# Landmark attention: operands formed as landmarks times weights, images overlapped, and the adds of the low-rank stage reordered

## The diff under test

**L2A.** q and k are no longer formed. Only the normalised, transposed tokens are kept (XT, for all images). DVE sums XT over the segments, once 96x2048 for an image instead of twice (`segments`); `landmarks` multiplies the sums with the weights (N=16); `operands` spreads them into BQ and BK; `blocks` forms kernel2's scores and multiplies BQ and BK with the turned weights (GQ, GK, new DMA load `wT`), so that the scores are GQ times XT with 192 instead of 96 channels to contract (`scores`). The loops over images are written out, and iteration i works on the tail of image i (scores, probabilities, kernel3 times v) and the front of image i+1 together. V, k3, k3T, the statistics and S3 have two buffers; the ring has three banks. POOL now normalises images 1 to 7 (`normalise`, eight instructions each) beside its two adds; its copies of q and BK are gone. Image 0 is normalised on DVE.

**L2B.** The last product swaps its operands, so that the result comes out turned (M2T).

**L2C.** Scores are XT times GK (128x192, K=2x96), the projection weights are multiplied with M2T first (`weights`), so the product 96x512 with M2, its copies and the copies of q and operands disappear. Scores of image b+1 are issued before the products of image b. The softmax multiplication moves from DVE to POOL, the add becomes four of 384 columns, and all copies of k1T go to ACT.

**L2F.** Image 0 is normalised on DVE instead of POOL. DVE's adds of image b-1 are split: the first two now stand before the expert sum of image b, the last two where they all stood.

In the diff, `full` waits until a ring bank is filled and `used` until it is emptied; `pos` waits on a positive value.

```diff
--- before.py
+++ after.py
@@ -1749,235 +1749,410 @@
 NGRP = B * G
 
 
-def landmark_scores(nc, X, QT, BKall, K2, T3, cst, w):
-
-
-    J, NB = 4 + 8 + T, 4
+def landmark_scores(nc, X, XT, GK, K2, T3, cst, w):
+
...
+        uses = []
+        for i in range(-1, B):
+            front = i + 1 < B
+            if front:
+                uses += [(i + 1, "turn", n, ("scalar", "vector")[n % 2]) for n in range(4)]
+            if i >= 0:
+                uses += [(i, "k3", n, ("vector", "scalar")[n % 2]) for n in range(4)]
+            if front:
+                uses += [(i + 1, "V", 0, "scalar"), (i + 1, "lm", 0, "vector"), (i + 1, "V", 1, "vector"), (i + 1, "S2", 0, "vector"),
+                         (i + 1, "GQ", 0, "scalar"), (i + 1, "GK", 0, "scalar"), (i + 1, "V", 2, "scalar"), (i + 1, "V", 3, "vector")]
...
+            def normalise(b):
+                pool.wait_ge(s_rs, b + 1)
+                pool.wait_ge(filled, index[b - 1, "turn", 3] + 1)
+                pool.sem_inc(s_pw, 1)
+                for t in range(T):
+                    i = nc.gpsimd.tensor_scalar(tok[:, t, :], X[:, b * T + t, :], mv[b % 2][:, t, 0:1], rstd[b % 2][:, t:t + 1],
+                                                ALU.subtract, ALU.mult)
+                i.then_inc(s_tok, 1)
...
+            pool.wait_ge(s_w, 96)
+            normalise(1)
+            for b in range(B):
+                if b + 2 < B:
+                    normalise(b + 2)
+                xb = X[:, b * T:(b + 1) * T, :]
+                used(pool, b, "V", 2)
...
+            def landmarks(b):
+                o = bank(b, "lm", 0)
+                pe.wait_ge(s_xm, b + 1)
+                for c in range(2):
+                    for g in range(G):
+                        for k in range(G):
+                            mm = nc.tensor.matmul(o[0:CG, (2 * c + g) * LM:(2 * c + g + 1) * LM],
+                                                  wt[:, k, c * C + g * CG:c * C + (g + 1) * CG], xm[:, k, :], start=(k == 0), stop=(k == 1))
...
+            def blocks(b):
+                o = bank(b, "S2", 0)
+                used(pe, b, "lm", 0)
+                for g in range(G):
+                    mm = nc.tensor.matmul(o[0:CG, g * CG:(g + 1) * CG], blk[0][:, g, :], blk[1][:, g, :], start=True, stop=True)
+                mm.then_inc(filled, 1)
+                for c, kind in ((0, "GQ"), (1, "GK")):
+                    o = bank(b, kind, 0)
+                    for k in range(G):
+                        for g in range(G):
+                            mm = nc.tensor.matmul(o[0:CG, k * C + g * CG:k * C + (g + 1) * CG], wT[:, 1 - c, g, k * CG:(k + 1) * CG],
+                                                  blk[c][:, g, :], start=True, stop=True)
...
+            def scores(b, g):
+                if g == 0:
+                    used(pe, b, "GQ", 0)
+                pos(pe, s_e3, 2 * (b - 1) + g + 1)
+                for f in range(2):
                     for k in range(G):
-                        mm = nc.tensor.matmul(bank(n)[:, 0:C], norm.xnT[:, k, t * P:(t + 1) * P], wt[:, k, 2 * C:3 * C],
+                        mm = nc.tensor.matmul(S3[:, g, f, :], GQ[:, k, g * CG:(g + 1) * CG], XT[:, b * G + k, f * 512:(f + 1) * 512],
                                               start=(k == 0), stop=(k == 1))
...
+            for i in range(-1, B):
+                tail, front = i >= 0, i + 1 < B
+                if tail:
+                    scores(i, 0)
+                    scores(i, 1)
+                if front:
+                    turn(i + 1)
+                if tail:
+                    turn_probs(i, 0)
+                    turn_probs(i, 1)
+                    weighted(i, 0)
+                if front:
+                    values(i + 1, 0)
+                    landmarks(i + 1)
+                    values(i + 1, 1)
+                if tail:
+                    weighted(i, 1)
+                if front:
+                    blocks(i + 1)
+                    values(i + 1, 2)
+                    values(i + 1, 3)
...
+            for i in range(-1, B):
+                tail, front = i >= 0, i + 1 < B
+                if tail:
+                    stats(i + 2)
+                    maxima(i, 0)
+                    inverse(i + 2)
+                    maxima(i, 1)
+                if front:
+                    turned(i + 1, 1)
+                    turned(i + 1, 3)
+                if tail:
+                    probs_copy(i, 0)
+                    probs_copy(i, 1)
+                if front:
+                    segments(i + 1)
+                if tail:
+                    inverse3(i, 0)
+                    inverse3(i, 1)
+                    divided(i, 0)
+                if front:
+                    operands(i + 1)
+                    values(i + 1, 1)
+                if tail:
+                    divided(i, 1)
+                if front:
+                    kernel2(i + 1)
+                    values(i + 1, 3)
+                    kernel2_done(i + 1)
...
-                product(6, c, VT, T3)
+                product(6, c, T3, VT)
...
+            def scores(b):
+                for n in range(SC):
...
+                            mm = nc.tensor.matmul(score[:, n, q * C:(q + 1) * C], XT[:, G * b + k, t * P:(t + 1) * P], GK[:, b, k, :],
+                                                  start=(k == 0), stop=(k == 1))
+                    mm.then_inc(s_sc, 1)
+
+            def weights(b):
+                pos(pe, s_add, 4 * b)
+                for k in range(G):
+                    mm = nc.tensor.matmul(outs[0:CG, 0, k * C:(k + 1) * C], M2T[:, G * b + k, :], wp[:, k, :], start=True, stop=True)
+                mm.then_inc(s_mw, 1)
...
+            def products(b):
+                for n in range(4):
+                    if n == 0:
+                        pe.wait_ge(s_mc, b + 1)
+                    pos(pe, s_add, 4 * b + n - 1)
+                    pe.wait_ge(s_tc, 4 * b + 2 * (n // 2) + 2)
...
+            scores(0)
+            pe.wait_ge(s_w, 16)
+            for b in range(B):
+                weights(b)
+                turn(b)
+                if b + 1 < B:
+                    scores(b + 1)
+                products(b)
...
+        @block.gpsimd
+        def _(pool):
+            for b in range(B):
+                for n in range(SC):
+                    pool.wait_ge(s_sm, 2 * (SC * b + n) + 2)
+                    pool.sem_inc(s_pw, 1)
+                    e = heads(E_[b % 2][:, n, :])
+                    nc.gpsimd.tensor_tensor(e, e, sm[:, n, :].to_broadcast([P, 24, LM]), ALU.mult).then_inc(s_k1, 1)
 
...
+            shift(0)
+            for n in range(SC):
+                sums(0, n)
+            for b in range(B):
+                if b + 1 < B:
+                    shift(b + 1)
...
+                    add(b, n)
+                    if b + 1 < B:
+                        sums(b + 1, n)
...
-            def add(b):
-                for n in range(4):
-                    f, j = n % 2, n // 2
+            def add(b, j):
+                for n in range(2 * j, 2 * j + 2):
+                    f = n % 2
...
                 mean_var(b + 3)
+                if b > 0:
+                    add(b - 1, 0)
                 done(10)
...
                 if b > 0:
-                    add(b - 1)
+                    add(b - 1, 1)
...
+                if b == 0:
+                    dve.wait_ge(s_rs, 1)
+                    for t in range(T):
+                        i = V.tensor_scalar(tok[:, t, :], X[:, t, :], mv[0][:, t, 0:1], rstd[0][:, t:t + 1], ALU.subtract, ALU.mult)
+                    i.then_inc(s_tok, 1)
```

More of the change, by code:

```diff
@@ new lines, in landmark_scores, with used, full, pos @@
+        index = {u[:3]: n for n, u in enumerate(uses)}
+        count = [sum(v[3] == u[3] for v in uses[:n + 1]) for n, u in enumerate(uses)]
+        def used(eng, b, kind, n):
+            at = index[b, kind, n]
+            eng.wait_ge(emptied[uses[at][3]], count[at])
+        def full(eng, b, kind, n):
+            at = index[b, kind, n]
+            eng.wait_ge(filled, at + 1)
+            return ring[:, at % NR, :]
+        def pos(eng, s, v):
+            if v > 0:
+                eng.wait_ge(s, v)
@@ L2075, in _ @@
                 act.wait_ge(s_pe, ITER * 24 + PRE + c + 1)
[L2076 removed]
+                nc.scalar.copy(chunk(M2T, c), out(6, c)).then_inc(s_a, 1)
         @block.vector
```

561 lines of the change are left out of this document (297 added, 264 removed).

## What the kernel has to compute

```
xn = layernorm(x);  q, k, v = split(xn @ w_qkv)
q_l, k_l = mean of q and of k over each of 16 segments of 64 tokens
kernel1 = softmax(q @ k_l.T * s);  kernel2 = softmax(q_l @ k_l.T * s);  kernel3 = softmax(q_l @ k.T * s)
x += (kernel1 @ iterative_inv(kernel2) @ (kernel3 @ v)) @ w_proj + b_proj
```

## Baseline

| | us |
|---|---|
| median of 3 runs (lowest, highest) | 6582.5 (6576.26, 6593.51) |
| the profiled execution's own time | 6597.88 |
| its span, first to last instruction | 6596.1 |
| L2A, from its first DMA issue to that of L2B | 456.6 |
| L2B | 118.3 |
| L2C | 226.4 |
| L2F, to the first DMA issue of the next stage | 142.8 |

### Its profile

One profiled execution on the slowest core, in us unless ns is written; L12 is line 12 of the kernel. 1 busy time (PEld: TensorE's weight loads), 2 busy tenths in 40 slices (PEclk: granted clock), 3 DMA queues, 4 the chain that ended last, 5 costly groups with the idle time before them and its releaser, 6 DMA issues. The chain is left out here.

```text
span 6596.1 us, 127972 instructions
## 1 busy us (share of the span) xinstructions
PE 5722.5 (87%) x43948; PEld 3138.6 (48%) x43948; DVE 3495.8 (53%) x5124; ACT 2486.4 (38%) x3342; POOL 2522.8 (38%) x2425
## 2 busy tenths in 40 slices
PE   8579999999977987668668879999999996789996
PEld 6553333333353335447544733333333335778885
DVE  4247777777745974443545346666666653531212
ACT  2225555555533221213241235555555551122221
POOL 0045555555621961110030155555555531062022
PEclk9789999999998998778768989999999998979998
DMA  4863444444424221000001543333333327657665
GB/s 145 262 181 90 92 93 92 92 92 92 92 63 155 66 61 33 0 0 2 0 1 55 180 124 107 107 107 107 107 106 106 106 86 237 199 208 236 203 231 183
DMA packets 839939, 742.05 MB, mean 112 GB/s; under 512 B 514997, under 2 KB 722581, under 8 KB 828854
## 3 DMA queue, kind: packets, MB, share of 16 engines
q1 hardware_dynamic: 827190, 710.83, 37.0%
q0 software_dynamic: 12288, 25.18, 1.1%
HBM read 464.00 MB, written 278.00 MB: 112 GB/s over the span
## 5 line engine op out<-in xcount | busy, mean ns | idle before, releaser
L1186 DVE TENSOR_REDUCE L3B_nmax<-L3B_R 128x1 bf16<-128x1024 f32 x768 | 941.3, 1227 | 634.8 <-PE L3B_R L1080 634.8
L1186 DVE TENSOR_REDUCE L0B_nmax<-L0B_R 128x1 bf16<-128x1024 f32 x768 | 937.1, 1223 | 395.6 <-PE L0B_R L1080 381.2
L1172 ACT ACTIVATE L0B_PT<-L0B_R 128x1024 f32<-128x1024 f32 x768 | 786.0, 1024 | 677.6 <-PE L0B_R L1090 648.5
L1172 ACT ACTIVATE L3B_PT<-L3B_R 128x1024 f32<-128x1024 f32 x768 | 752.9, 1023 | 576.2 <-PE L3B_R L1090 576.2
L1090 PE MATMUL L0B_R<-L0B_QS,L0B_KS 64*128 64x512 bf16 (+1 forms) x6144 | 807.3, 383 | 48.4 <-issue 40.4
L1116 PE MATMUL L3B_O<-L3B_PT,L3B_VA 128*64 128x512 f32 x3072 | 743.6, 605 | 0.0
L1090 PE MATMUL L3B_R<-L3B_QS,L3B_KS 64*128 64x512 bf16 (+1 forms) x6144 | 730.6, 377 | 3.0 <-DMA L3B_QS<-scr_max 3.0
L1090 PEld LDWEIGHTS L0B_R<-L0B_QS,L0B_KS 64*128 64x128 bf16 (+1 forms) x6144 | 261.0, 95 | 515.6 <-issue 213.1
L1090 PEld LDWEIGHTS L3B_R<-L3B_QS,L3B_KS 64*128 64x128 bf16 (+1 forms) x6144 | 299.4, 94 | 329.8 <-ACT L3B_PT L1172 5.7
L1111 PE MATMUL L0B_O<-L0B_PT,L0B_VA 128*32 128x256 f32 x6144 | 421.1, 391 | 1.3 <-issue 1.0
L3007 ACT ACTIVATE L3F_hidden<-L3F_H,L3F_weights 128x256 f32<-128x256 f32 x474 | 181.7, 483 | 489.1 <-PE L3F_H L2939 489.1
(11 more groups left out here) (399 smaller groups left out, 8848.7 us busy)
## 6 DMA issues: line engine op xcount, KB each, us to landing
L3F_weights<-in_L3F_w SPq DMA_DIRECT2D x79, 1251.0 KB, 5.9
scr_sumsL<-L3B_OT SPq DMA_DIRECT2D x96, 512.0 KB
L3C_sums<-scr_sumsL SPq DMA_DIRECT2D x96, 512.0 KB, 10.0
scr_rel<-L0R_terms SPq DMA_DIRECT2D x64, 384.0 KB
L0B_raw<-scr_rel SPq DMA_DIRECT2D x192, 128.0 KB
L3B_raw<-scr_rel SPq DMA_DIRECT2D x384, 64.0 KB
scr_parts<-L0B_qk_parts SPq DMA_DIRECT2D x96, 224.0 KB, 2.3
scr_parts<-L3B_qk_parts SPq DMA_DIRECT2D x96, 224.0 KB, 2.2
```

Of the source, the lines that this page charges most:

```text
L1172: nc.scalar.activation(PT[:, (8 * u + j) % NPT, :, :], score_pair(u, j), ACT.Exp).then_inc(s_exp, 1)
L1186: nc.vector.tensor_reduce(nmax[:, u % 2, 4 * t:4 * t + 1], pair.rearrange("p j n -> p (j n)"), AX, ALU.max, negate=True).then_inc(s_mx, 1)
```

## Measured

Change in run time: -5.8%.

The changed kernel takes 6200.23 us (median of 4 runs, 6186.94 to 6207.41), the one before 6581.11 in the same comparison (4 runs, 6576.26 to 6593.51): a ratio of 0.9416, 95% interval 0.9395 to 0.9438, 381 us less. The forecast was 6215, range 6190 to 6295. The profiled execution took 6204.73 us, with a span of 6202.7 and a mean granted clock of 0.94. One of the runs further down was slow throughout, 8918.83 us at a clock of 0.60 (the kernel with unread work at the starts alone); it is left out of that kernel's median.

A forecast was written before the change was run, and what follows sets the result against it. The prediction took the kernel as bound by stages run one after another with barriers, no engine filling L2A. Savings of 257 (L2A), 97 (L2C) and 14 (L2F) sum to 368, taking the median 6582.5 to 6215 us, range 6190 to 6295.

The forecast's parts named there:

- L2A, 257 less: Stage L2A falls from 456.6 to 200 us: start 25, seven iterations of 23, last tail 13, barrier 1.
- The walk through the iteration: L2A step by step: segment sums ready 0.4 us early, each bank emptied at least 0.05 us before its next use.
- L2B, 0: Stage L2B keeps all its instructions, so its time changes by 0.
- L2C, 97 less: Stage L2C falls from 226.4 to 129.5 us, with 15 us an image.
- the loop that was named: L2C: last sum, POOL's multiplication, half the transposes, next scores, first product pair, four DVE rounds; 14.7 us, taken as 15.
- L2F, 14 less: Stage L2F: image 0 normalised on DVE gives 6 us, earlier first adds seven times 1.15, or 8.
- The port lock: L2A: K2's division waits up to 3.4 us for POOL's addition; 21 us in seven iterations, 6236; chance 0.2.
- the likeliest case: Whole kernel at 6215 us, K2's division in L2A near 0.36 us; chance 0.64.
- the two signs of being wrong: L2A: a PE wait over 1 us recurs, or POOL ends its two additions after the statistics should have begun.
- The clock in L2C: PE's clock stays low in L2C, its 13.4 us an image becoming 26.8: 96 us more, 6311; chance 0.08.
- The overlap: L2A's front waits for the tail, so the overlap fails: some 10 us an iteration, 70 more, 6285; chance 0.05.
- Slower: Kernel slower than before: POOL's L2C multiplication would have to take 12.4 us instead of 0.95; chance 0.015.

The follow-up runs named there:

- The relaxed wait: Changed kernel with L2C's product of weights waiting for the third add of the image before, no longer the fourth: 6199.27 us.
- the run on VectorE: Changed kernel with all of L2C's multiplications by the reciprocal sums on VectorE in place of POOL: 6232.05 us.

## Afterwards

### Why the prediction was right, step by step

- **L2A, 257 less: 259.7.** The iteration was put at 23 from 22.2 of work and 0.4 of waits; it is 22.0 to 22.3. In it TensorE is busy for 21.55 and waits 0.2 to 0.7, so the work was put 0.65 too high and the bare sum of 22.2 is near the period partly by that. VectorE 14.8, ScalarE 9.5 and POOL 14.75 an iteration are the 14.7, 10 and 14.9 of the text. The first scores start 25.2 us into the stage (25). Seven iterations took 154.9 (161), the last tail and the barrier 16.7 (14): the two errors cancel in part. The price of the small products with 16 columns, which had no row before, is that of 96x96 (16 of them take 1.50 us, and the next product starts after 1.35, 0.084 each).
- **The walk through the iteration** was right in its order and in the one step that matters: the segment sums end 0.15 us before TensorE asks (0.4 forecast). It was wrong on the banks: TensorE waits 0.27 to 0.43 us for one, where each was to be empty 0.05 early.
- **L2B, 0: 2.7 less.** Its first instruction started 2.15 us into the stage and not 4.0, behind a constant's DMA. Why that landed earlier was not tried.
- **L2C, 97 less: 102.1.** The loop was put at 14.7 and taken as 15; it is 14.20. Its mis-sized term is the four rounds on VectorE, 1.5 each with gaps: they take 1.30, since the records of successive steps overlap a little and leave no gap. By stretches: to the first transposes 12.7 us (15.4 forecast), the seven rounds 102.6 (105; the first, partly at the lower level, is 17.5), behind them 9.0 (9). And the loop that was named, through POOL's last multiplication, is not the one that paces: TensorE waits for VectorE's last add (0.65) and for a copy of ScalarE (0.33), not for POOL. The relaxed wait shows that the named loop is next, 0.25 us shorter. POOL's step is 0.84 (0.95 by scaling other shapes). By the rule of the Trainium skill (GPSIMD Engine Reference, section 4.1) it would be twice VectorE's 0.557; the trace has 1.5 times, and the run on VectorE shows that following the advice would have cost 22 us here.
- **L2F, 14 less: 12.6.** The number is near, the way to it was in part another. The first image was put at 6: its transposes do start 6.0 us earlier in the stage, but the first logits only 4.2 (22.6 against 26.8), since ScalarE's copies come later, as shown above. From the first logits to the last it is 7.0 us less (92.2 against 99.3), 8 forecast as seven times 1.15. But the 2.41 that was read in one image was not the wait of all: before, TensorE waited there 1.10 us in three images, 2.41 and 2.35 in two, 1.67 and 4.45 in the last two; now 1.10 to 1.17 in six and 3.07 in the last. So the first two periods did not change (9.72 and 17.82), the image of the earlier trace rows became 1.5 us shorter, 1.24 of it by the wait, and over the stretch idle time rose while busy time fell by 8.8: the 7.0 came through the clock, which no term of the sum held. That it is near the 8 is luck. Another 1.4 came behind the last logits. No run undoes the split of the adds by itself, so whether the split is what raised the clock is not shown.
- **The port lock (0.2)** was half right. K2's multiplication takes 1.26 to 1.66 us in six iterations and not the 0.36 that the likeliest case had: the lock is there, because the addition ended after the multiplication was asked for. With that, one of the two signs of being wrong did appear: POOL ended its additions at 2601.12, when the statistics should have begun (2600.2, had the multiplication taken 0.36). The forecast of 3 us a slip did not come: the iterations are 22.02 us where the lock is shortest and 22.25 where the multiplication takes 1.65, so it costs at most some 0.25 us each. Two microseconds more on POOL cost 9.9 us.
- **The clock in L2C (0.08)** stayed up with waits of 0.65 and 0.33; with one of 2.15 it did not in most images. **The overlap (0.05)** came about. **Slower (0.015)** had no ground: 0.84 us for the step.

### What to carry to other kernels

First count what TensorE must do at the upper level of its clock; when the rest of an iteration fits beside it, as in L2A, that sum is close to the time (22.2 against 22.0 to 22.3). Where a loop through several engines is longer, as in L2C (13.4 against 14.2), it is only the lower bound. When a wait is removed, look whether the clock gives it back: a wait is worth its length only where the clock is the same before and after. A wait read in one image is not yet the wait of all: list it for each before multiplying. A slower engine that stands idle can be the right place for a step if it takes work off the one that paces the loop.
